# The weight chain of a cross-attention in another order of products

**Profiler page.** One profiled execution on the slowest core, in us unless ns is written; L12 is line 12 of the kernel. 1 busy time (PEld: TensorE's weight loads), 2 busy tenths in 40 slices (PEclk: granted clock), 3 DMA queues, 4 the chain that ended last, 5 costly groups with the idle time before them and its releaser, 6 DMA issues.

```text
span 241.1 us, 4710 instructions
## 1 busy us (share of the span) xinstructions
PE 222.9 (92%) x1762; PEld 154.7 (64%) x1762; DVE 156.3 (65%) x270; ACT 123.3 (51%) x298; POOL 111.1 (46%) x148
## 2 busy tenths in 40 slices
PE   7999999999989969999999999999999869977990
PEld 2765665665855636776677676777777547856870
DVE  2276465656661786468887777382898994358654
ACT  2513555556256264655666665642663553265580
POOL 4295930111121468546666666355464656116102
PEclk9999999999999999999999999999999999999998
DMA  6999700000000590000000000000000000000011
GB/s 229 420 405 405 287 0 3 0 1 3 3 1 11 108 207 6 3 0 0 3 0 1 3 0 3 1 0 3 0 0 3 1 0 3 0 0 3 0 45 44
DMA packets 4341, 13.28 MB, mean 55 GB/s; under 512 B 480, under 2 KB 992, under 8 KB 4192
## 3 DMA queue, kind: packets, MB, share of 16 engines
q1 hardware_dynamic: 3888, 10.90, 11.8%
q0 software_dynamic: 288, 1.57, 3.5%
q10 hardware_dynamic: 144, 0.52, 0.6%
HBM read 14.04 MB, written 0.52 MB: 60 GB/s over the span
## 4 chain that ended last, share of the span: by engine, by line
PE 78%; DVE 12%; ACT 3%; POOL 3%; issue 2%; POOLq 0%; DVEq 0%
PE ps L717 11%; PE ps L730 11%; PE ps L699 8%; PE ps L473 6%; PE ps L678 5%; PE ps L744 5%; PE ps L542 3%; PE ps L521 3%; PE ps L801 3%; PE ps L433 2%; DVE xs L1264 2%; DVE xmneg L1213 2%; PE ps L488 2%; PE ps L624 2%; PE ps L529 2%
## 5 line engine op out<-in xcount | busy, mean ns | idle before, releaser
L368 POOL TENSOR_TENSOR Pq<-Pq,xrcp 128x512 f32<-128x512 f32 x62 | 63.0, 1045 | 44.0 <-DVE xrcp L1227 43.8
L1003 ACT ACTIVATE Pq<-ps,xmneg 128x512 f32<-128x512 f32 x64 | 43.1, 691 | 4.5 <-DVE xmneg L1213 4.5
L717 PE MATMUL ps<-f_sb,Pq 128*128 128x128 f32 x256 | 35.4, 279 | 4.4 <-DVE probs L1222 2.8
L1213 DVE TENSOR_REDUCE xmneg<-ps 128x2 f32<-128x1024 f32 x32 | 37.5, 1214 | 2.6 <-PE ps L699 2.3
L1012 ACT ACTIVATE probs<-ps 128x512 f32<-128x512 f32 x32 | 19.4, 605 | 37.9 <-PE ps L717 37.9
L717 PEld LDWEIGHTS ps<-f_sb,Pq 128*128 128x128 f32 x256 | 27.8, 141 | 15.6 <-issue 11.1
L730 PE MATMUL ps<-probs,kv_dup 128*64 128x256 f32 x256 | 31.2, 385 | 0.1
L1222 DVE COPY probs<-ps 128x512 f32<-128x512 f32 x32 | 22.0, 686 | 13.5 <-PE ps L717 13.5
L943 ACT ACTIVATE probs<-ps 128x1024 f32<-128x1024 f32 x16 | 16.4, 1024 | 20.3 <-PE ps L488 20.3
L337 POOL TENSOR_TENSOR CN<-CT,rcp 128x256 f32<-128x256 f32 x8 | 5.8, 727 | 42.8 <-DVE rcp L1141 35.3
L1110 DVE TENSOR_REDUCE mpad<-ps 128x4 f32<-128x1024 f32 x16 | 19.3, 1209 | 7.7 <-PE ps L473 7.7
(11 more groups left out here) (133 smaller groups left out, 386.0 us busy)
## 6 DMA issues: line engine op xcount, KB each, us to landing
wu_sb<-in_wu SPq DMA_DIRECT2D x4, 640.0 KB, 11.3
wm_sb<-in_wm SPq DMA_DIRECT2D x4, 512.0 KB, 12.1
wb_sb<-in_wb SPq DMA_DIRECT2D x4, 384.0 KB, 10.2
wa_sb<-in_wa SPq DMA_DIRECT2D x4, 256.0 KB, 9.7
w13T<-in_w POOLq DMA_DIRECT2D x1, 1024.0 KB, 8.3
f_sb<-in_f ACTq DMA_DIRECT2D x1, 512.0 KB, 4.7
kvb_sb<-in_kvb SPq DMA_DIRECT2D x1, 512.0 KB, 7.6
x_nat<-in_x_rows SPq DMA_DIRECT2D x1, 512.0 KB, 15.5
```

Of the source, the lines that this page charges most:

```text
L368: g.tensor_tensor(Pq[:, n % 2, qt, hh, :], Pq[:, n % 2, qt, hh, :], xrcp[:, n % 2, qt, hh:hh + 1].broadcast_to([P, LK]), ALU.mult).then_in ...
L717: mm = pe.transpose(ps[:, 4 + hh, kc * P:(kc + 1) * P], Pq[:, n % 2, qt, hh, kc * P:(kc + 1) * P], ident)
L1003: a.activation(Pq[:, n % 2, qt, hh, :], ps[:, 2 * qt + hh, :], ACT.Exp, bias=xmneg[:, n % 2, qt, hh:hh + 1], accum_out=xsums[:, n % 2, qt, ...
L1213: v.tensor_reduce(xmneg[:, n % 2, qt, :], ps[:, 2 * qt:2 * qt + 2, :], AX.X, ALU.max, negate=True).then_inc(xmax_sb, 1)
```

**Starting point.**

- three runs: 242.75, 248.20, 248.16 us; median 248.16 us
- the profiled execution: 242.84 us, span 241.1 us
- TensorE matmul (PE) busy: 222.9 us, 92% of the span
- TensorE weight load (PEld) busy: 154.7 us, 64%
- VectorE (DVE) busy: 156.3 us, 65%
- ScalarE (ACT) busy: 123.3 us, 51%
- GpSimd (POOL) busy: 111.1 us, 46%
- chain of waits that ended last: PE 78%, DVE 12%, ACT 3%, POOL 3%, issue 2%
- mean granted TensorE clock: 0.995 of full speed

**Reference program.**

```python
q_hk = (hidden_q @ Wq.T).reshape(b, s, H, K)                # H=16, K=128
q_big = jnp.einsum('bshk,hkq->bshq', q_hk, w_kc_q)          # q: 192
q_r = jnp.einsum('bshq,hqr->bhsr', q_big, W_qr)             # r: 64
k_r = jnp.einsum('bld,hdr->bhlr', kv_rope, W_kr)            # d: 64
scores = jnp.einsum('bhsr,bhlr->bhsl', q_r, k_r)
```

**Modification.** Step A now multiplies w_kc_q (turned) by W_qr: the result is the turned product of the two, 64 x 128 a head, with the two heads of a pair in the upper and lower half of one PSUM bank. Its contraction over 192 is a product over 128 rows, with the two heads in column groups, and one over 64 rows, with the heads in both row and column groups; both move 128 columns. ScalarE's copy of A goes from 128x256 to 128x128 elements. Step B is then one product a head, with W_kr turned, over 64 rows. The wait for wb moves from step B to step A. The array wa is packed anew and has the same size.

```diff
-WA_N = 2 * (192 + DC)
+WA_N = 4 * DC + 2 * DC + 2 * DC
-        A_sb = sb("A_sb", [P, 2, P], scope=early)
+        A_sb = sb("A_sb", [P, P], scope=early)
             def step_A(p):
 
                 c = p // 2
-                w = wa_sb[:, c, (p % 2) * 256:(p % 2) * 256 + 256]
-                for q0, q1, o0, o1 in [(0, P, 0, P), (P, 192, 0, DC)]:
-                    for k in range(2):
-                        rows = slice(DC * k, DC * k + DC)
-                        po = DC * k if q0 else 0
-                        mm = pe.matmul(ps[po:po + q1 - q0, 5 + k, q0 // 2:q0 // 2 + DC], w[rows, q0:q1], w[rows, 192:256],
-                                       start=True, stop=True)
+                for k in range(2):
+                    h = 2 * (p % 2) + k
+                    pe.matmul(ps[DC * k:DC * k + DC, 5, 0:P], wa_sb[:, c, h * DC:(h + 1) * DC],
+                              wb_sb[:, c, h * P:(h + 1) * P], start=True, stop=False, tile_position=(0, DC * k))
+                for k in range(2):
+                    rows = slice(DC * k, DC * k + DC)
+                    mm = pe.matmul(ps[rows, 5, 0:P], wa_sb[rows, c, (4 + p % 2) * DC:(5 + p % 2) * DC],
+                                   wb_sb[rows, c, (4 + p % 2) * P:(5 + p % 2) * P], start=False, stop=True,
+                                   tile_position=(DC * k, DC * k))
                 return mm
...
                     if p % 2 == 0:
                         pe.wait_ge(ld_wa[p // 2], 16)
+                        pe.wait_ge(ld_wb[p // 2], 16)
                     mm = step_A(p)
...
                 if p % 2 == 0:
-                    pe.wait_ge(ld_wb[c], 16)
                     pe.wait_ge(ld_wu[c], 16)
                 for k in range(2):
-                    h = 2 * (p % 2) + k
-                    pe.matmul(ps[:, 5 + k, P:P + DC], wb_sb[:, c, h * P:(h + 1) * P], A_sb[:, k, 0:DC], start=True, stop=False)
-                for k in range(2):
                     rows = slice(DC * k, DC * k + DC)
-                    pe.matmul(ps[:, 5 + k, P:P + DC], wb_sb[rows, c, (4 + p % 2) * P:(5 + p % 2) * P],
-                              A_sb[rows, k, DC:P], start=False, stop=True)
+                    pe.matmul(ps[:, 5 + k, P:P + DC], A_sb[rows, :], wa_sb[rows, c, (6 + p % 2) * DC:(7 + p % 2) * DC],
+                              start=True, stop=True, tile_position=(DC * k, 0))
...
-                    a.activation(A_sb[:], ps[:, 5:7, 0:P], ACT.Copy).then_inc(A_out, 1)
+                    a.activation(A_sb[:], ps[:, 5, 0:P], ACT.Copy).then_inc(A_out, 1)
```

More of the change, by code:

```diff
@@ L1397, in packed_inputs @@
     woT = z['L0_xattn_Wo'].T.reshape(NH, P, D)
-    wa = np.zeros((4, P, 2, 256), np.float32)
+    wa = np.zeros((4, P, 8, DC), np.float32)
     wb = np.zeros((4, P, 6, P), np.float32)
@@ L1404, in packed_inputs @@
         rows = slice(DC * (h % 2), DC * (h % 2) + DC)
-        wa[g, rows, p, 0:192] = qr[h].T
-        wa[g, rows, p, 192:256] = kr[h].T
+        wa[g, :, k] = qr[h][0:P]
+        wa[g, rows, 4 + p] = qr[h][P:192]
+        wa[g, rows, 6 + p] = kr[h].T
         wb[g, :, k] = cq[h].T[0:P]
```

**Effect.** Faster: a run takes 1.4% less time than it did.

| | before | after |
|---|---|---|
| median of the runs | 245.45 us (242.10 to 248.20, 4 runs) | 239.05 us (238.76 to 239.55, 4 runs) |
| the profiled execution, its span | 242.84 us, 241.1 us | 239.55 us, 237.8 us |
| TensorE matmul busy | 222.9 us | 219.3 us |
| ScalarE busy | 123.3 us | 122.5 us |
| from the first product of L426 to the first query product | 8.09 to 78.57: 70.48 us | 8.18 to 75.25: 67.07 us |

The ratio of after to before is 0.9863, 95% interval 0.9826 to 0.9900. The executions of the kernel before at 248 to 254 us show a lower granted TensorE clock (0.94 to 0.97 of full speed against 0.995), so the ratios, and the medians in the experiments, are taken without such executions, and single steps are priced from the traced ones, all at 0.993 to 0.996.

A forecast was written before the change was run, and what follows sets the result against it. TensorE was taken to bound the stage: 0.39 us a pair saved, up to 0.12 given back, in eight pairs 2.2 to 3.4 us. From 242.84 us less 3.0 us: 239.8 us, range 238.0 to 244.8 us.

The forecast's parts named there:

- size of step A: Weight products of a head pair: step A goes from 0.63 us to 0.6 to 0.75 us, giving back up to 0.12.
- TensorE sets the pace there: Between 30 and 60 us TensorE is busy all 30.00 us, so a pair's TensorE cost is paid in full, eight times.
- step B's remaining product: Step B keeps a product in the form of L619 (64 rows, 128 weight columns, 64 moving columns): four instructions, 0.37 us.
- nothing behind takes the gain back: After the pair's products: the reduction ends at 52.00 us, the transposes needing it start at 52.86 us, some 0.9 us slack.
- the earlier wait for the weights wb: Wait for wb, same bytes as before: can cost something at the first pair only; no size given.
- ScalarE's shorter copy: ScalarE's copy of A halves, but ScalarE waits for TensorE anyway; no gain counted for it.
- The way to slower that was named: Step A's column groups do not overlap, 0.14 us an instruction: A 1.1 us, a pair loses about 0.1, time 243.6 us.

**Why the prediction was right, but for the size of step A with its neighbour.**

The main cause of the gain is TensorE time that went out of a stage which TensorE paces. For each pair of heads the weight products run in three steps, A, B and M (first, second and last of the chain). The new order needs no product of step B over 128 rows. Those four instructions took 0.39 us a pair, in eight pairs 3.12 us; left out of the old kernel and nothing else changed, they took 3.14 us off the stretch that holds the eight pairs, from the first up-projection product to the first query product (70.48 to 67.34 us). The change took 3.41 us off the same stretch, and the profiled span fell by 3.3 us, from 241.1 to 237.8 us.

Point by point:

- That TensorE sets the pace there, so that what a pair costs it is paid in full, held. It is busy in all 30.00 us between 30 and 60 us before and after, and the run without the long product gave back all that its instructions had taken.
- That step B's remaining product costs what the old product over 64 rows cost held to the digit: 0.37 us.
- The size of step A, with step M just ahead of it, did not hold. The forecast left M at its 0.58 us and gave step A 0.60 to 0.75 us against 0.63 us before: 1.18 to 1.33 us for both, between a gain of 0.03 and a loss of 0.12 us a pair. Both together took 1.21 us and take 1.16 us, a gain of 0.05 us. Where it comes from shows in the starts of their instructions (start us, us, engine, line, operation; M is L578 before and L580 after, step A is L569 before and L566 with L570 after, L529 is what follows). Before:

```profile
47.22 0.65 PE L578 MATMUL ps<-wm_sb,B_sb 128*64 128x256 f32 x4
47.80 0.56 PEld L569 LDWEIGHTS ps<-wa_sb 64*128 64x128 f32 x8 [0.39 <-issue]
47.80 0.70 PE L569 MATMUL ps<-wa_sb 64*128 64x64 f32 x8
48.43 0.70 PE L529 MATMUL ps<-CT,f_sb 128*128 128x256 f32 x2
```

and after:

```profile
45.22 0.65 PE L580 MATMUL ps<-wm_sb,B_sb 128*64 128x256 f32 x4
45.48 0.36 PEld L566 LDWEIGHTS ps<-wb_sb,wa_sb 128*64 128x64 f32 x4
45.70 0.39 PE L566 MATMUL ps<-wb_sb,wa_sb 128*64 128x128 f32 x4
46.02 0.20 PEld L570 LDWEIGHTS ps<-wb_sb,wa_sb 64*64 64x64 f32 x4 [0.17 <-issue]
46.02 0.44 PE L570 MATMUL ps<-wb_sb,wa_sb 64*64 64x128 f32 x4
46.38 0.70 PE L529 MATMUL ps<-CT,f_sb 128*128 128x256 f32 x2
```

- By these starts step A takes 0.68 us (45.70 to 46.38 us), within the forecast, and step M fell from 0.58 to 0.48 us. Before, the weight loads stood idle for 0.39 us ahead of step A; now its loads start at 45.48 us, while M's products run, and its first product follows M without that stop. So the 0.58 us that the forecast left with M, and halved for step A, held a stop of 0.10 us before the next instruction that does not occur there any more. The chain of waits sets its border between M and step A 0.1 us later: it has M at 0.58 us and step A at 0.22 + 0.36 = 0.58 us; the sum is the same. The new first loads have M's form (128 rows, 64 columns), the old ones did not; that this is why the stop is gone was not tried apart.
- A pair therefore saves 0.44 us and not 0.27 to 0.42 us: it takes 6.66 us where it took 7.10 us.
- The sum by the trace: 8 x 0.39 us for step B, and 6 x 0.05 us for steps M and A, make 3.42 us, against 3.41 us measured. Step A counts in six pairs alone, where the forecast counted eight: in the first one TensorE waits for VectorE's reduction behind it in both kernels (1.24 us), and so it does in the third. So 239.8 us was forecast from 242.84 us; the profiled execution after took 239.55 us, and the median is 239.05 us. The forecast came this close because step B's 0.39 us a pair, which it had right, is nearly the whole sum.
- That nothing behind takes the gain back held, with less room than before. The transposes that wait for VectorE's reduction had 0.86 us of slack and have 0.47 us.
- That the earlier wait for the weights wb can cost something at the first pair: it cost nothing there. From the first up-projection product to the first pair's product U it took 8.88 us (8.09 to 16.97 us) and takes 8.49 us (8.18 to 16.67 us), shorter by step B's 0.39 us.
- That ScalarE's shorter copy is worth nothing held. The copy fell from 0.38 to 0.28 us, and with the wide copy put back the stretch is 67.07 us, as without it; the kernel took 239.14 us.
- The way to slower that was named, step A at 1.1 us because its column groups do not overlap, needs more than a missing overlap. With both heads in one column group, so that the first four products ran one after the other, a pair took 6.87 us, still less than the old 7.10 us. Only with each head's products filling all 128 weight columns as well did step A take 1.06 us, a pair 7.14 us, and the kernel 242.41 us, ratio to the kernel before 0.9985 (0.9966 to 1.0004): in that form the new order takes 0.35 us off the stretch and gains nothing that can be told from noise in the whole time.

How the column groups do it was shown by keeping weights of 64 columns but putting both heads in one group: the four instructions of the product over 128 rows then took 0.43 us in place of 0.22 us in the chain of waits, and their products started one by one, 0.11 us apart, where two at a time had started. The Trainium skill, "TensorE: Matmul & The Clock Gate", section "Part 3: Packing small matmuls — row/col tiling", says that products whose outputs lie in different column groups run concurrently in one array; the trace agrees, 0.22 us against 0.43 us. That makes 1.27 us of the stretch.

The other 1.79 us that came back where all 128 weight columns were filled (70.13 against 68.34 us) go with the full-width instructions: 0.27 us in each of six pairs, the rest in the first and third. By the starts, the 0.27 us are the stop behind M, which is back (M takes 0.58 us again and the loads stand idle for 0.39 us), 0.1 us more between the first two of the four products over 128 rows, and 0.06 us in the other four instructions. The weight loads took 0.182 to 0.192 us each against 0.129 to 0.137 us, but whether their length or their form is what delays the products was not tried apart and stays open.

**To carry to other kernels.**

Where one engine is busy throughout a stage, price a new order of small products by that engine's starts, and check that the rest (here a copy and a reduction) has slack. A product whose result has only 64 rows a head can share the array with the other head's by column groups; choose the order of a chain so that the long contraction is the one that can be placed so. With full-width weights in place of it the new order of this chain was worth nothing that could be measured (ratio 0.9985), with it 0.9863.

When a neighbour's time is scaled to fewer columns, take the stop in it out first, and ask behind which instructions of the new sequence a stop will stand: here one of 0.10 us a pair went away behind step M, and that is what the forecast missed.

**What was not expected of the hardware.**

Step M and the four float32 instructions behind it, always with the same 128 moving columns and contraction over 128 rows in these four, took 0.80 us from M's first product to the next group's when the four lay in two column groups, 1.01 us in one group of 64 weight columns, and 1.22 us with all 128 weight columns filled. The step from 1.01 to 1.22 us was not foreseen: it is not a slower product, as the last three of the four start 0.11 us apart in both forms, but 0.10 us of stop ahead of the first and 0.1 us more between the first two.
